# Expert blocks in two parts: 40 full ones from the first 24 tiles at once, routing of the last 8 tiles and a second table between them

## What was changed

The first 24 tiles are counted by themselves. During attention a first table lists 40 blocks from them, full ones alone, and those begin right after attention. The last two tiles' remaining steps, the routing of the last eight tiles, their 16 scatters (one for a block, after blocks 9 to 23) and a second table for blocks 40 to 70 are put between the first 24 blocks, which are unrolled. Some buffers move, so that blocks no longer share memory with the exponentials' side buffers, and the blocks' PSUM banks are others. The number of blocks stays 71. The diff, cut:

```diff
+FULL = 40
+FULL_TILES = TILES - BATCH_TILES
+UNROLLED = 24
...
-        wq_sb = sb("wq_sb", [P, DC, D])
+        projecting = sb("projecting", [P, 8 * D])
+        wq_sb = projecting[:, 6 * D:8 * D].rearrange("p (c n) -> p c n", c=DC)
...
-        xt = sb("xt", [P, 2, D])
-        xn = sb("xn", [P, 2, D])
-        xnT = sb("xnT", [P, 2, DC, P])
+        xt = projecting[:, 0:2 * D].rearrange("p (t d) -> p t d", t=2)
+        xn = projecting[:, 2 * D:4 * D].rearrange("p (t d) -> p t d", t=2)
+        xnT = projecting[:, 4 * D:6 * D].rearrange("p (t c k) -> p t c k", t=2, c=DC)
...
-        xg = hi[:, 0:GROUP * 2 * D].bitcast(F32).rearrange("p (s d) -> p s d", s=GROUP)
-        xgT = lo[:, 4 * D:8 * D].rearrange("p (s a c k) -> p s a c k", s=2, a=2, c=DC)
+        xg = projecting[:, 0:GROUP * D].rearrange("p (s d) -> p s d", s=GROUP)
+        xgT = projecting[:, GROUP * D:6 * D].bitcast(F16).rearrange("p (s a c k) -> p s a c k", s=2, a=2, c=DC)
...
-        y = [v[:, at:at + 2 * D].bitcast(F32) for v, at in ((lo, 0), (lo, 2 * D), (lo, 8 * D), (hi, 8 * D))]
+        y = [projecting[:, 6 * D:7 * D], projecting[:, 7 * D:8 * D]] + [v[:, 8 * D:10 * D].bitcast(F32) for v in (hi, lo)]
...
-        XTp = banks[:, 6, :]
-        Y = banks[:, 7, :]
+        XTp = banks[:, 4, :]
+        Y = banks[:, 5, :]
...
+            def load_rows(g):
+                if g > 0:
+                    sp.wait_ge(idg_ready, GROUP * (g - 1) + 1)
+                if g == 0:
+                    sp.wait_ge(meta_step, FULL_STEPS)
+                    sp.wait_ge(scattered, 16 * (2 * FULL_TILES + 1))
+                if g == FULL // GROUP:
+                    sp.wait_ge(meta_step, FULL_STEPS + REST_STEPS)
+                    sp.wait_ge(scattered, 16 * (2 * TILES + 1))
+                starts = [sp.value_load(off[0:1, bass.ds(g * GROUP + j, 1)], min_val=0, max_val=LIST_ROWS - P) for j in range(GROUP)]
+                for j, v in enumerate(starts):
+                    t = g * GROUP + j
+                    sp.dma_start(lst[:, bass.ds(t, 1), :].rearrange("p o a -> p (o a)"), list_dram[bass.ds(v, P)]).then_inc(lst_loaded, 16)
...
-            for n in range(TICKS + 2):
+            for n in range(TILES + 1):
                 p, par = divmod(n, 2)
                 load_xr(n - 1)
+                if n == TILES:
+                    load_rows(0)
...
-            for g in range(LISTS_AHEAD):
-                load_rows(g)
+            load_rows(1)
+            store(TILES - 2)
             for t in range(BLOCKS):
                 turn_hidden(t)
+                if t == 2:
+                    store(TILES - 1)
...
+            def scatter_one(b, t, k):
+
+                if t == 0 and k == 0:
+                    pool.wait_ge(rt_step, ROUTE_STEPS * (b + 1) + 1)
+                gate_op()
+                pool.indirect_dma_start(
+                    out=list_dram, out_offset=bass.IndirectOffsetOnAxis(ap=pos[:, k, t:t + 1], axis=0),
+                    in_=ent[:, t, k, :], in_offset=None).then_inc(scattered, 16)
...
-                if 0 <= routed < B - 1 and t < T8 - 1:
+                if 0 <= routed < B - 2 and t < T8 - 1:
                     for unit in range(t, t + 1 + t // (T8 - 2)):
+                        scatter(routed, unit)
+                if routed == B - 2 and t < 3:
+                    for unit in range(3 * t, min(3 * t + 3, T8)):
                         scatter(routed, unit)
...
-            for t in range(T8):
-                scatter(B - 1, t)
-
-            pool.wait_ge(n2_stored, 16 * (TILES + 2))
-            pool.wait_ge(x2_stored, 16 * (TILES + 2))
-            for last in (E * PIECES - LATE - 2, E * PIECES - 1):
-                pool.wait_ge(*second_parts_done(last))
-
-            def gather(t, j, count):
+
+            pool.wait_ge(n2_stored, 16 * (FULL_TILES + 2))
+            pool.wait_ge(x2_stored, 16 * (FULL_TILES + 2))
+            pool.wait_ge(pj_full, PJ_USE[PAIRS - 1, "q"] + 1)
...
+            for t in range(GROUP):
+                gather(t, t, rows=n2_dram[0:FULL_TILES * P])
+            rstd2(TILES - 2)
+            residual(TILES - 1)
+            for t in range(GROUP, AHEAD):
+                gather(t, t % GROUP, rows=n2_dram[0:FULL_TILES * P])
+            rstd2(TILES - 1)
+            for t in range(UNROLLED):
+                gather(t + AHEAD, (t + AHEAD) % GROUP, rows=n2_dram[0:FULL_TILES * P])
+                add_rows(t, t % GROUP)
+                for nth in range(t - 9, t - 8 + t // (UNROLLED - 1)):
+                    if nth >= 0:
+                        scatter_one(B - 1, *divmod(nth, 2))
+            pool.wait_ge(n2_stored, 16 * (TILES + 2))
+            pool.wait_ge(x2_stored, 16 * (TILES + 2))
...
-            for n in range(TICKS + 2):
+            for n in range(TILES + 1):
                 if n == 1:
                     pe.wait_ge(v_done, 6 * B)
                     pe.wait_ge(v_zero, 7)
                 tick(n)
-            count_experts(B - 1)
-
-
-            pe.wait_ge(pj_empty, PJ_USE[PAIRS + 2, "count"] + 1)
-            pe.wait_ge(meta_step, META_STEPS)
-            for last in (E * PIECES - LATE - 2, E * PIECES - 1):
-                pe.wait_ge(*second_parts_done(last))
...
+            pe.wait_ge(meta_step, FULL_STEPS)
             turn_tokens(0, 0, 0)
-            for t in range(LEAD):
-                turn_tokens(t + 1, t + 1, 0)
-                up(t, t)
-            for j in range(ROUND):
-                step(j, j, 0)
-            with pe.Fori(1, ROUNDS) as r:
+            turn_weighed(TILES - 1)
+            turn_tokens(1, 1, 0)
+            for last in (E * PIECES - LATE - 2, E * PIECES - LATE - 1):
+                pe.wait_ge(*second_parts_done(last))
+            up(0, 0)
+            turn_attn(TILES - 1)
+            turn_tokens(2, 2, 0)
+            up(1, 1)
+            project_out(TILES - 1)
+            pe.wait_ge(*second_parts_done(E * PIECES - 1))
+            for t in range(UNROLLED):
+                step(t, t % ROUND, t // ROUND)
+                if t == 1:
+                    turn_n2(PAIRS - 1)
+                if t == 2:
+                    logits(PAIRS - 1)
+                if t == 7:
+                    count_experts(B - 1)
+            pe.wait_ge(meta_step, FULL_STEPS + REST_STEPS)
...
+            take_weighed(TILES - 1)
+            for i in pieces_of(TILES + 1):
+                first_piece(i)
+            ln2_apply(TILES - 2)
             take_xgT(0, 0)
             for t in range(2 * TURNED):
                 step(t, t, 0)
+                if t == 0:
+                    take_atT(TILES - 1)
+                if t == 2:
+                    ln2_apply(TILES - 1)
+                if t == 3:
+                    take_n2T(PAIRS - 1)
+                if t == 5:
+                    router_exp(B - 1)
...
+            def full_blocks(part):
+
+                past, past_n, at = past_of[0], past_n_of[0], slice(0, FULL)
+                if part == 0:
+                    tabled(V.tensor_scalar(low, cnt[0:1, :], float(1 - P), None, ALU.add))
+                    tabled(V.tensor_tensor(over, low.unsqueeze(2).broadcast_to([1, E, 32]), multiples, ALU.is_gt))
+                    tabled(V.tensor_reduce(blocks, over, AX.X, ALU.add))
+                    tabled(V.tensor_tensor_scan(ends, unit, blocks, 0.0, ALU.mult, ALU.add))
+                    tabled(V.tensor_scalar(upto[:, 1:E + 1], ends, float(FULL), None, ALU.min))
+                    tabled(V.tensor_tensor(past, js[:, at].unsqueeze(2).broadcast_to([1, FULL, E - 1]), over_blocks(ends[:, 0:E - 1], FULL), ALU.is_ge))
+                    tabled(V.tensor_reduce(expert[:, at], past, AX.X, ALU.add))
+                if part == 1:
+                    tabled(V.tensor_tensor(past_n, past, over_blocks(blocks[:, 0:E - 1], FULL), ALU.mult))
+                    tabled(V.tensor_reduce(start[:, at], past_n, AX.X, ALU.add))
+                    tabled(V.tensor_tensor(within[:, at], js[:, at], start[:, at], ALU.subtract))
+                    tabled(V.tensor_scalar(within[:, at], within[:, at], float(P), None, ALU.mult))
+                    tabled(V.scalar_tensor_tensor(off[:, at], expert[:, at], float(LIST), within[:, at], ALU.mult, ALU.add))
+                    tabled(V.tensor_scalar(exw[:, at], expert[:, at], float(2 * EW), None, ALU.mult))
+                    assert table_steps == FULL_STEPS
...
+            def rest_blocks(part):
+
+                n = TABLE - FULL
+                past, past_n, at = past_of[1], past_n_of[1], slice(FULL, TABLE)
+                if part == 0:
+                    tabled(V.tensor_tensor(used, upto[:, 1:E + 1], upto[:, 0:E], ALU.subtract))
+                    tabled(V.tensor_tensor(over, cnt[0:1, :].unsqueeze(2).broadcast_to([1, E, 32]), multiples, ALU.is_gt))
+                    tabled(V.tensor_reduce(blocks, over, AX.X, ALU.add))
+                    tabled(V.tensor_tensor(blocks, blocks, used, ALU.subtract))
...
-            for n in range(TICKS + 2):
+            for n in range(TILES + 1):
```

(132 more changed lines are left out.)

## What the kernel has to compute

```python
x = x + _L0_xattn_ref(_layernorm(x), ctx_1024, ctx_1024, Wq, bq, Wk, bk, Wv, bv, Wo, bo)   # 16 heads, 154 keys
x = x + _L0_ffn_ref(_layernorm(x), router_w, router_b, expert_up, expert_down)

def _L0_ffn_ref(x, router_w, router_b, expert_up, expert_down):    # x_flat: 4096 x 256, 8 experts
    probs = jax.nn.softmax(x_flat @ router_w + router_b, axis=-1)
    top_w, top_idx = jax.lax.top_k(probs, 2)
    comb = jnp.sum(top_w[..., None] * jax.nn.one_hot(top_idx, 8), axis=1)
    for e in range(8):
        h = jax.nn.gelu(x_flat @ expert_up[e].T, approximate=False)    # hidden width 1024
        output = output + comb[:, e:e + 1] * (h @ expert_down[e].T)
```

## Where the time went without the edit

| | before |
|---|---|
| median time | 853.05 us (852.61 to 862.71, 3 executions) |
| the profiled execution | 858.82 us, span 857.0 us |
| TensorE matmul busy | 731.3 us (85%) |
| VectorE, ScalarE, GpSimd busy | 449.1, 447.4, 480.6 us |

### Its profile

The page is one execution under the profiler, slowest core; times in us unless marked ns, Lnnn a source line. Parts: engine busy times, 40 slices in busy tenths (PEclk is TensorE's granted clock), DMA queues, the critical chain, the costliest instruction groups (busy, mean ns, idle before and its releaser), DMA issues.

```text
span 857.0 us, 20938 instructions
## 1 busy us (share of the span) xinstructions
PE 731.3 (85%) x6130; PEld 525.4 (61%) x6131; DVE 449.1 (52%) x1267; ACT 447.4 (52%) x811; POOL 480.6 (56%) x655
## 2 busy tenths in 40 slices
PE   6798999799888898893019999899999999999994
PEld 4466777577666676672005666566666666666663
DVE  3666777857587678753304444344444444444441
ACT  2167776667666776662005554455555554555551
POOL 7135554557667777655643564556656565565543
PEclk9689999989999999996559999999999999999998
DMA  6323444334433343322016988897989899898992
GB/s 164 86 84 121 124 121 121 110 87 115 112 113 118 111 125 107 103 55 74 1 32 109 149 141 132 133 126 135 150 145 142 140 141 141 135 149 144 157 135 46
DMA packets 225644, 99.29 MB, mean 116 GB/s; under 512 B 175746, under 2 KB 215043, under 8 KB 225571
## 3 DMA queue, kind: packets, MB, share of 16 engines
q1 hardware_dynamic: 208082, 79.82, 43.9%
q0 software_dynamic: 15760, 18.05, 14.5%
q10 hardware_dynamic: 1728, 0.47, 0.4%
HBM read 36.70 MB, written 18.03 MB: 64 GB/s over the span
## 4 chain that ended last, share of the span: by engine, by line
PE 35%; DMA 10%; issue 3%; POOL 3%; SPq 0%; POOLq 0%; ACT 0%; DVE 0%; ACTq 0%; DVEq 0%
PE banks L840 17%; PE banks L854 16%; DMA out_dram<-lo,ids 6%; DMA out_dram<-hi,ids 2%; POOL list_dram L512 2%; PE banks L828 2%; DMA hi<-n_dram,idg 1%; DMA list_dram<-ent,pos 1%; POOL gate L480 1%; DMA lst<-list_dram 0%; SPq L430 0%; POOLq L112 0%; SPq L425 0%; DVE lo L1328 0%; ACT lo L1018 0%
## 5 line engine op out<-in xcount | busy, mean ns | idle before, releaser
L840 PE MATMUL banks<-W,lo 128*128 x852 | 197.1, 381 | 4.4 <-issue 2.4
L854 PE MATMUL banks<-W,SX 128*128 x1704 | 197.8, 273 | 1.3 <-DVE lo L1343 1.3
L854 PEld LDWEIGHTS banks<-W,SX 128*128 128x128 f16 x1704 | 166.4, 98 | 36.3 <-issue 2.6
L1336 DVE SCALAR_TENSOR_TENSOR area<-SX,area 128x512 f16<-128x512 f32 x142 | 98.6, 694 | 164.7 <-ACT area L1030 162.6
L480 POOL TENSOR_TENSOR gate<-gate 128x1 f32<-128x1 f32 x174 | 80.2, 461 | 146.3 <-DMA out_dram<-lo,ids 46.1
L1078 DVE TENSOR_REDUCE mx<-banks 128x2 f32<-128x308 f32 x256 | 115.1, 472 | 68.2 <-PE banks L647 66.4
L840 PEld LDWEIGHTS banks<-W,lo 128*128 128x128 f16 x852 | 83.6, 98 | 92.6 <-issue 10.1
L1026 ACT ACTIVATE SX<-banks 128x512 f32<-128x512 f32 x142 | 84.8, 597 | 70.6 <-PE banks L840 69.0
L683 PE MATMUL banks<-SX,W 128*34 128x128 f32 x1536 | 109.6, 281 | 10.1 <-DVE attn L1100 6.3
L925 ACT ACTIVATE SX<-banks 128x512 f32<-128x512 f32 x160 | 91.8, 596 | 44.2 <-PE banks L671 42.7
L1018 ACT ACTIVATE lo<-banks 128x256 f16<-128x256 f32 x71 | 27.2, 384 | 156.9 <-PE banks L828 155.2
(11 more groups left out here) (133 smaller groups left out, 953.3 us busy)
## 6 DMA issues: line engine op xcount, KB each, us to landing
hi<-experts_dram SPq DMA_DIRECT2D x32, 256.0 KB
lo<-experts_dram SPq DMA_DIRECT2D x32, 256.0 KB, 3.2
area<-area SPq DMA_DIRECT2D x192, 32.0 KB
xt<-x_dram SPq DMA_DIRECT2D x16, 256.0 KB, 2.9
xr<-x_dram SPq DMA_DIRECT2D x32, 128.0 KB, 3.8
out_dram<-x SPq DMA_DIRECT2D x32, 128.0 KB
n_dram<-n SPq DMA_DIRECT2D x32, 128.0 KB, 1.9
SX<-area SPq DMA_TRANSPOSE x142
```

The costliest lines, as they stand in the source:

```text
L840: last = mm(UP[par][u], xgT[:, par, xa, c, :], W16[:, bass.ds(v + (at + wa * PIECE), PIECE)], start=c == 0 and n == 0, stop=c == DC - 1 an ...
L854: last = mm(Y[:, 0:D], hT[slot][:, k // 4, ha, k % 4], W16[:, bass.ds(v + (at + wa * PIECE), D)], start=k == 0 and n == 0, stop=k == F // ...
L1336: V.scalar_tensor_tensor(hN[slot][:, u, 1], hh[:, par, u * 512:(u + 1) * 512], H_SCALE, hN[slot][:, u, 0], ALU.mult, ALU.subtract).then_in ...
```

## Forecast, written ahead of the run

It took TensorE as the limit from 448 us on, output additions as pacing the early blocks, and a 61 us gap before them as nearly idle. Sum: 853 - 52 + 5 + 5 + 2 = 813 us, between 804 and 825.

## Measured

Run time went down by 3.6%.

The changed kernel takes 827.28 us (median of 4: 818.82 to 834.22) against 852.83 us before (849.0 to 862.71). Two of its four executions took over 1.5% longer than the fastest of them; compared without such executions, the ratio is 0.9641, with a 95% interval of 0.9587 to 0.9695, so it is faster by 3.6%, about 31 us. Timed again beside the experiments, on another occasion, the ratio was 0.9624 (0.9572 to 0.9676). The profiled executions are 36.5 us apart (spans 857.0 and 820.5 us); that of before was 6 us above its kernel's median, and in which stage those 6 us lie no trace shows. So some 5 us of the profiled distance are not the change's.

What follows compares the result with a forecast made beforehand.

Steps and rivals of the forecast that it cites:

- a start 52 us earlier: Between attention and the expert blocks: the first up-projection starts near 396 us instead of 448.46, 52 us earlier.
- 12 us given back: Costs set against the earlier start: 5 us TensorE work between blocks, 5 us scatters, 2 us in attention's last ticks.
- the other explanation: Rival stated with the experiments: the chain of additions into the output sets the end whenever blocks start; no chance given.
- what stays before the first up-projection is ... 9 us, so it starts near 396: After attention: last index copy, one gather, a transposition, its two copies and one normalisation, estimated at 9 us.
- Sixteen scatters between the additions: Early blocks, paced by output additions: 16 scatters enter the same queue between them, 0.3 us each, 5 us.
- The bad outcome that was feared: Early blocks: each scatter holds up the next addition or gather by about 3 us, returning 48 us; time about 856.
- Work of the last tiles between blocks: Between blocks: projection, transposes, logits and counting of the last tiles, with their waits, cost about 5 us of TensorE.
- Attention's last ticks: End of attention: the first table, 13 small linked steps, and three scatter pairs a tick cost 2 us.
- From 448 on, TensorE is the limit: Expert blocks: TensorE is the limit, 99.8% busy later, 5.4 to 5.7 us a block with transposes; early blocks excepted.
- the forecast's two rows: Early blocks: additions into the output, each waiting for the one before, take 5.1 to 6.2 us of transfer plus issue.

## Afterwards

### Why the prediction was right in its direction and near in its sum, and what was mis-sized

It said 813 us, between 804 and 825, from a start 52 us earlier less 12 us given back. Measured was a ratio of 0.9641 to the kernel before (0.9587 to 0.9695), some 31 us less where 40 were forecast, and 817.24 us against 849.17, 32 us, when timed again. At that ratio the changed kernel stands at 822 us, inside the range; the median of all its four executions, 827.28, lies above it. The way and the main mechanism were right; not all terms were. In the profiled pair two errors partly offset each other: the start came 45.4 us earlier instead of 52, and 8.9 us came back behind it instead of 12. That is 36.5 us; the rest, down to 31, is that the profiled execution of before was 6 us above its median.

- **The main cause: the expert blocks start 45.4 us earlier.** Before, TensorE had nothing of weight to do between attention's last logits at 386.72 us and the first up-projection at 448.46 us, while the last tiles were routed and GpSimd issued 16 scatters in a row. In the changed kernel the same two points are at 387.20 and 403.01 us. With the last tiles' output steps, routing and counting put back into that gap and nothing else, the first up-projection came 17.8 us later and the kernel took 830.84 us instead of 817.24: the end moves with the start. That run moved 17.8 of the 45.4 us; the kernel before, where the scatters and the whole table lie in the gap too, is the other end. So the other explanation, that the chain of additions sets the end whenever the blocks start, is ruled out.
- **The mis-sized step: "what stays before the first up-projection is ... 9 us, so it starts near 396".** It took 15.8 us from the last logits, and the start was at 403.01. The sum took the list rows for loaded. In fact the last scatter of tiles 16 to 23 landed only at 385.44, and SyncE's reading of offsets, the load of the rows and VectorE's copy of the indices took until 391.9, 6.5 us; VectorE sat 5.7 us of it waiting for the rows. A second wait lay behind: not one gather but four, and then the last tile but one's normalisation on GpSimd, to 400.1, before ScalarE could copy the first tokens. When the scatters were issued in two ticks instead of three and the offsets read ahead of the wait, the stretch fell from 15.1 to 9.5 us, but not because the rows came sooner: their loads were issued at 383.1 us with the edit as without it, and attention's last logits moved from 382.29 to 391.00, as eight scatters in a row on GpSimd held up one of attention's ticks. The kernel stayed at 818.1 us. That the stretch can be 9 us without such a loss is not shown.
- **Sixteen scatters between the additions, 5 us forecast.** Without them block 40 came 223.2 us after block 0; in four profiles of kernels that have them between the blocks it came after 226.9 to 231.4 us. So the size, 3.7 to 8.2 us, agrees. The forecast put them into the transfers' queue. With them and without, the transfer engines were busy for a share of 0.93 and 0.92 in the stretch from 520 to 560 us, while GpSimd was busy 30.7 and 22.8 us of it, which points to its program order; no run shows the two apart. The bad outcome that was feared, 3 us for each scatter, was 0.23 to 0.51: the scatter is issued while the addition before it is on its way, 3.9 to 6.3 us in which GpSimd would mostly have waited.
- **Work of the last tiles between blocks, 5 us forecast.** This was too much. The inserted groups on TensorE (transposes, projection, logits, counting) last 3.7 us together by the timeline, and blocks 0 to 8 take 43.9 us against 41.5 before, and 41.5 again with that work back in the gap. By block 40 nothing of it can be seen: 229.2 us with it between the blocks, 229.1 with it in the gap.
- **Attention's last ticks, 2 us forecast.** From tile 28's maxima to tile 31's it took 27.0 us before and 29.5 us after (29.1 in another execution of the changed kernel), some 2.5 us more. What that is worth in the total isn't shown, as single executions of one kernel ended attention up to 4.9 us apart.
- **"From 448 on, TensorE is the limit" holds, later.** From 700 to 800 us it was busy 99.8% of the time in both kernels. The early blocks are otherwise: before the change, too, blocks 12 to 20 took 49.7 us where eight later ones take 43.4, with no scatter between them. The additions there took 3.9 to 6.2 us, not 5.1 to 6.2 as the forecast's two rows had it.

Where the 9.1 us that the blocks take longer in the profiled pair come from is shown in part only. The scatters are 3.7 to 8.2 us of it, the inserted work is 2.4 us by block 8 and not to be seen by block 40, and the rest are delays that come at other blocks in every execution (around 64 to 68 in one of them).

### What to carry to other kernels

When a serial tail of one stage (here routing of the last tiles and a row of scatters) keeps the main engine idle, work that doesn't depend on it can be split off by count (40 full blocks from the first 24 tiles) and started over it; the gain is the time by which the start moves, read from the first instruction of the next stage. Size the new start by its own chain, from the last input that it needs, not by the old gap less the removed parts. And before a queue's work is moved earlier to shorten that chain, see what stands behind it in the same engine's program order: here the gap shrank by 5.6 us and the tick before it grew by 5.4, with nothing gained.

### What the chip showed that I had not expected

- A scatter of 128 entries of 8 bytes takes as long to land as an addition of 128 rows of 1 KB: 4.20 us for the last one before the gap and 5.40 before the change, against 3.9 to 6.3 for the additions between the early blocks. GpSimd's own entry is over after 1.0 to 1.4 us for a scatter and some 1.6 us for an addition. The Trainium skill, "Perfetto Trace Analysis", section "DMA Instruction — SWDGE (GPSIMD)", says that the profiler's end of such an instruction is the end of descriptor generation, not of the data's movement. The trace agrees: the semaphore of the scatter issued at 381.24 us came at 385.44, the instruction's entry ended at 382.20.
- TensorE's granted clock in the changed kernel was 1.00 from 385 to 390 us, 0.64 from 390 to 395 and 0.50 from 395 to 400, after TensorE had gone idle at 388; 0.50 is the 1.2 GHz level. Twelve matmuls of the first up-projection took 5.30 us there and 2.75 us for the next block. By these two, even a gap of 9 us cost some 2.5 us of TensorE's time more at its end.
- Two executions of one and the same kernel had attention's last logits at 387.20 and 382.29 us. For a change in a later stage times are better counted from the stage's first instruction than from the start of the span.
